# Attention on pairs of heads in the two row halves of the array, with q and k in two fp32r parts

## The diff under test

q and k are split into two fp32r parts, not three bf16 parts: the values go high by high, low by high and high by low, 48 rows. Two heads are taken as a pair, head e in rows 64e to 64e+47, its maxima (two parts) in rows 64e+48 and 64e+49. A unit x is a pair and half of the queries, again with 16 steps and as many 128x512 blocks as before; neighbouring matmuls of pS and of pM take the two heads in turn. The third part's work in `qkv` goes: one subtraction on DVE and one conversion on ACT for each of the 32 items. The maxima are turned by four fp32 transposes and go to the rows of q straight from on-chip memory. Loads are for a pair, in two buffers instead of four. The diff, cut to its core:

```diff
@@ -39,13 +39,18 @@
 EPS = 1e-5
 NH = B * H
 KT = T // P
-PARTS = 3
-SPLIT = 6
-QROWS = SPLIT * DH
+PARTS = 2
+QROWS = 3 * DH
 MROWS = QROWS + PARTS
+SIDE = 64
+PAIRS = NH // 2
+UNITS = 2 * PAIRS
+HT2 = T // 2 // P
 LEAD = 5
-HEADS = 4
-LOADS = 12 * 16
+BUFS = 2
+CYCLE = 2 * BUFS
+LOADS = 8 * 16
+MROW_LOADS = 2 * 16
 EARLY = 4
 FT = 4
 HT = P // DH
...
@@ -943,17 +947,26 @@
         def load_parts(sp, n, dq, dk, sm):
-            for s in range(2):
-                at = 0
-                for part, copies in ((0, 3), (1, 2), (2, 1)):
-                    rows = slice((s * SPLIT + at) * HALF, (s * SPLIT + at + copies) * HALF)
-                    view = qk_parts.rearrange("(b w g a s h d) t -> w s b g h a d t", b=B, w=2, g=FT // 2, a=PARTS, s=2, h=HT)
-                    at_head = (bass.ds(n // H, 1), bass.ds((n // HT) % 2, 1), bass.ds(n % HT, 1))
-                    qs = view[(0, s) + at_head + (part,)].rearrange("b g h d t -> (b g h d) t")
-                    ks = view[(1, s) + at_head + (slice(0, copies),)].rearrange("b g h a d t -> (b g h) a d t")
-                    sp.dma_start(dq[rows, :], qs.unsqueeze(0).to_broadcast([copies, HALF, T])).then_inc(sm, 16)
-                    sp.dma_start(dk[rows, :], ks[0]).then_inc(sm, 16)
-                    at += copies
+            view = qk_parts.rearrange("(b w g as h d) t -> w b g as h d t", b=B, w=2, g=FT // 2, h=HT, d=HALF)
+            b, g = n // (H // 2), (n // (HT // 2)) % 2
+            for e in range(2):
+                at_head = (bass.ds(b, 1), bass.ds(g, 1))
+                h = bass.ds((n % (HT // 2)) * 2 + e, 1)
+                r = SIDE * e
+                qs = view[(0,) + at_head + (slice(None), h)].rearrange("b g as h d t -> (b g as h) d t")
+                ks = view[(1,) + at_head + (slice(None), h)].rearrange("b g as h d t -> (b g as h) d t")
+                sp.dma_start(dq[r:r + 2 * DH, :].bitcast(F32), qs).then_inc(sm, 16)
+                sp.dma_start(dk[r:r + DH, :].bitcast(F32), ks[0:2]).then_inc(sm, 16)
+                sp.dma_start(dq[r + 2 * DH:r + QROWS, :].bitcast(F32), qs[0:2]).then_inc(sm, 16)
+                sp.dma_start(dk[r + DH:r + QROWS, :].bitcast(F32), ks).then_inc(sm, 16)
+        def max_scores(pe, bank, q, k, half, s):
+            e, j, t = s % 2, (s // 2) % 4, half * HT2 + s // 8
+            r = SIDE * e
+            return nc.tensor.matmul(bank, q[r:r + QROWS, t * P:(t + 1) * P], k[r:r + QROWS, j * CHUNK:(j + 1) * CHUNK],
+                                    start=True, stop=True)
...
+                spl = [sb(scope, f"spl{r}", [P, PARTS, CHUNK], F32R) for r in range(RING)]
...
                     for s in range(4 * EARLY):
-                        t, j = divmod(s, 4)
                         wait(pe, m_reduced, s - 1)
-                        nc.tensor.matmul(pQ[:, s % 2, :], hq0[0:QROWS, t * P:(t + 1) * P], hk0[0:QROWS, j * CHUNK:(j + 1) * CHUNK],
-                                         start=True, stop=True).then_inc(m_scored, 1)
+                        max_scores(pe, pQ[:, s % 2, :], hq0, hk0, 0, s).then_inc(m_scored, 1)
...
@@ -1068,23 +1074,19 @@
                             if k % FT == 3 and not (last and k >= FT):
                                 evacuate(2 * i + k // FT + 1, 1 - k // FT)
                             high(n, k % RING, 2 * i + k // RING)
-                            if not (isinstance(i, int) and i == 0 and k < LAG):
-                                middle(n - LAG, (k - LAG) % RING)
                     pair_loop(act, None, lambda: evacuate(0, 0), body, NCH // 2)
-                    total = ITEMS * (NCH // 2)
-                    for n in range(total - LAG, total):
-                        middle(n, n % RING)
                 @block.gpsimd
                 def _(pool):
                     def add(n, k):
                         pool.wait_ge(q_read, n + 1)
-                        wait(pool, rem_made, n - RING + 1)
+                        wait(pool, hi, n - RING + 1)
+                        wait(pool, low, n - RING + 1)
                         nc.gpsimd.tensor_tensor(out=tr[k % RING][:], in0=ta[k % 2][:], in1=tb[k % 2][:], op=ALU.add).then_inc(summed, 1)
                     def lowest(n, r):
-                        pool.wait_ge(mid, n + 1)
-                        nc.gpsimd.tensor_tensor(out=spl[r][:, 2, :], in0=rem[r][:], in1=spl[r][:, 1, :], op=ALU.subtract).then_inc(low, 1)
+                        pool.wait_ge(hi, n + 1)
+                        nc.gpsimd.tensor_tensor(out=spl[r][:, 1, :], in0=tr[r][:], in1=spl[r][:, 0, :], op=ALU.subtract).then_inc(low, 1)
...
-                            if not (isinstance(i, int) and i == 0 and k < LAG + 1):
-                                lowest(n - LAG - 1, (k - LAG - 1) % RING)
-                    pair_loop(pool, None, lambda: norm_rstd(pool, nb, 0, 0), body, NCH // 2)
+                            if not (isinstance(i, int) and i == 0 and k < LAG):
+                                lowest(n - LAG, (k - LAG) % RING)
+                    def head():
+                        nc.gpsimd.memset(hk0[32:SIDE, :].bitcast(F32), 1.0).then_inc(half_set, 1)
+                        nc.gpsimd.memset(hk0[SIDE + 32:P, :].bitcast(F32), 1.0).then_inc(ones_set, 1)
+                        pool.wait_ge(ones_set, 1)
+                        pool.wait_ge(half_set, 1)
+                        norm_rstd(pool, nb, 0, 0)
...
@@ -1145,8 +1149,6 @@
                             rope(n, k, 2 * (i % 2) + q)
                             if f == 1 and more:
                                 norm_apply(dve, nb, c + 1, 1 - q)
-                            if not (isinstance(i, int) and i == 0 and k < LAG):
-                                remainder(n - LAG, (k - LAG) % RING)
                             if f in (1, 2):
                                 g = f - 1
                                 dve.wait_ge(v_made, 2 * c + g + 1)
...
-                hq = [hq0] + [sb(scope, f"hq{r}", [MROWS, T], BF16) for r in range(1, HEADS)]
-                hk = [hk0] + [sb(scope, f"hk{r}", [MROWS, T], BF16) for r in range(1, HEADS)]
+                hq = [hq0] + [sb(scope, f"hq{r}", [P, T], F32R) for r in range(1, BUFS)]
+                hk = [hk0] + [sb(scope, f"hk{r}", [P, T], F32R) for r in range(1, BUFS)]
                 RING = 4
-                pt = [sb(scope, f"pt{r}", [P, T]) for r in range(RING)]
-                vh = [sb(scope, f"vh{q}", [P, KT, 32]) for q in range(2)]
-                mx4 = [mx40, sb(scope, "mx41", [P, KT, 4])]
-                mx = sb(scope, "mx", [P, KT])
-                ma = sb(scope, "ma", [P, 3, KT])
-                mp = sb(scope, "mp", [P, PARTS, 32], BF16)
-                mt = sb(scope, "mt", [P, PARTS, 32], BF16)
+                pt = [sb(scope, f"pt{r}", [P, 2, 2, CHUNK]) for r in range(RING)]
+                vh = [sb(scope, f"vh{q}", [P, KT, 2, 32]) for q in range(2)]
+                mx4 = [mx40, sb(scope, "mx41", [P, 4 * KT])]
+                mx = sb(scope, "mx", [P, 2, HT2])
+                mp = sb(scope, "mp", [P, 2, PARTS, HT2], F32R)
+                mt = sb(scope, "mt", [32, P])
                 oe = [sb(scope, f"oe{q}", [P, CHUNK]) for q in range(2)]
                 den = sb(scope, "den0", [P, H * T // P])
                 pS = ps(scope, "pS", [P, 2, 2, CHUNK])
...
-                    def max_to_rows(h, r):
+                    def max_to_rows(x, r):
+                        f = r % 2
+                        sp.wait_ge(m_turned, x + 1)
+                        for e in range(2):
+                            row = SIDE * e + QROWS
+                            dst = hq[r // 2][row:row + PARTS, f * (T // 2):(f + 1) * (T // 2)].bitcast(F32)
+                            at = e * PARTS * HT2
+                            sp.dma_start(dst, mt[at:at + PARTS * HT2, :]).then_inc(m_rows[f], 16)
+                    def body(x, r):
                         q = r % 2
-                        sp.wait_ge(m_turned, h + 1)
-                        sp.dma_start(max_rows[q], mt[:].rearrange("p a i -> p (a i)")).then_inc(max_stored, 16)
-                        sp.wait_ge(max_stored, 16 * (h + 1))
-                        src = max_rows[q].rearrange("(b j) (a i) -> a j b i", b=4, a=PARTS)[:, 0:KT]
-                        for a in range(PARTS):
-                            sp.dma_start(hq[r][QROWS + a:QROWS + a + 1, :].rearrange("o (j b i) -> o j b i", j=KT, b=4),
-                                         src[a:a + 1]).then_inc(m_rows[q], 16)
...
+                        elif r % 2 == 0 and not (isinstance(x, int) and x == 0) and exists(x + 2):
+                            sp.wait_ge(scored, HALFS * x)
+                            nxt = (r // 2 + 1) % BUFS
+                            load_parts(sp, x // 2 + 1, hq[nxt], hk[nxt], hd_loaded[nxt])
...
+                        if exists(x + 1):
+                            max_to_rows(x + 1, (r + 1) % CYCLE)
+                    def store(x, r):
+                        f = r % 2
```

(168 more changed lines are left out.)

116 lines of the change are left out of this document (37 added, 79 removed).

## The computation

```python
def _L0_attn_ref(x, w_qkv, b_qkv, w_proj, b_proj, sin, cos):
    qkv = (x @ w_qkv + b_qkv).reshape(b, n, 3, H, DH).transpose(2, 0, 3, 1, 4)
    q, k, v = (qkv[0], qkv[1], qkv[2])
    prefix = n - sin.shape[-2]
    q = jnp.concatenate([q[:, :, :prefix, :], _rope_apply(q[:, :, prefix:, :], sin, cos)], axis=-2)
    k = jnp.concatenate([k[:, :, :prefix, :], _rope_apply(k[:, :, prefix:, :], sin, cos)], axis=-2)
    attn = jnp.einsum('bhqd,bhkd->bhqk', q, k) * scale
    attn = jax.nn.softmax(attn, axis=-1)
    out = jnp.einsum('bhqk,bhkd->bhqd', attn, v)
    out = out.transpose(0, 2, 1, 3).reshape(b, n, c)
    return out @ w_proj + b_proj
x = x + 0.5 * _L0_ffn_ref(_layernorm(x), ...)
x = x + _L0_attn_ref(_layernorm(x), ...)
x = x + 0.5 * _L0_ffn_ref(_layernorm(x), ...)
```

## The kernel as it stood

| | |
|---|---|
| time, median of 3 | 2551.67 us (2549.53 to 2551.92) |
| span of the profiled execution | 2551.1 us |
| PE busy in the span | 2248.4 us (88%) |
| DVE busy in the span | 1984.1 us (78%) |
| ACT busy in the span | 1277.1 us (50%) |
| POOL busy in the span | 555.0 us (22%) |
| pM reduction on DVE (L1381), 2032 of them | 1287.3 us busy, 167.5 us idle before them |
| exponentials on ACT (L1367), 1024 of them | 996.3 us busy, 482.2 us idle before them |

### Its profile

How to read it: one execution, slowest core, us unless ns; L and a number is a source line. 1 busy time by engine, 2 the same in 40 slices (tenths; PEclk the granted TensorE clock), 3 DMA queues, 4 the chain that set the end, 5 groups by cost and what they waited for, 6 DMA issues and landing times. The chain is left out here.

```text
span 2551.1 us, 40380 instructions
## 1 busy us (share of the span) xinstructions
PE 2248.4 (88%) x12753; PEld 1108.3 (43%) x12753; DVE 1984.1 (78%) x3678; ACT 1277.1 (50%) x1365; POOL 555.0 (22%) x629
## 2 busy tenths in 40 slices
PE   4289996677999999999999999999999996639998
PEld 4289995331222322222322222232232224539997
DVE  5467665888988888888888888888888845746765
ACT  2132221221566666666666666666676682222222
POOL 5634432663000000000000000000000002634443
PEclk9999998885999999999999999999999997769998
DMA  7534344222000100001001001000010012414442
GB/s 259 180 100 112 87 113 125 68 81 86 25 23 19 35 18 27 26 19 33 21 19 35 18 21 33 18 28 25 18 33 22 6 44 96 172 60 113 112 94 39
DMA packets 118870, 157.17 MB, mean 62 GB/s; under 512 B 28964, under 2 KB 94820, under 8 KB 118628
## 3 DMA queue, kind: packets, MB, share of 16 engines
q1 hardware_dynamic: 98564, 120.83, 14.6%
q0 software_dynamic: 17664, 27.41, 5.6%
q10 hardware_dynamic: 2464, 6.60, 0.7%
HBM read 94.55 MB, written 64.44 MB: 62 GB/s over the span
## 5 line engine op out<-in xcount | busy, mean ns | idle before, releaser
L1381 DVE TENSOR_REDUCE mx<-pM 128x1 f32<-128x512 f32 x2032 | 1287.3, 686 | 167.5 <-PE pM L1298 163.8
L1367 ACT ACTIVATE pt<-pS 128x1024 f32<-128x1024 f32 x1024 | 996.3, 1021 | 482.2 <-PE pS L1305 480.9
L1298 PE MATMUL pM<-hk,hq 96*128 96x512 bf16 x2032 | 717.4, 390 | 7.2 <-DVE mx L1381 1.6
L1305 PE MATMUL pS<-hq,hk 99*128 99x512 bf16 x2048 | 612.3, 381 | 14.4 <-issue 13.2
L1316 PE MATMUL pOv<-pt,vh 128*32 128x512 f32 x4096 | 548.4, 608 | 0.7 <-ACT pt L1367 0.7
L1298 PEld LDWEIGHTS pM<-hk,hq 96*128 96x128 bf16 x2032 | 196.5, 97 | 644.3 <-DVE mx L1381 464.5
L1305 PEld LDWEIGHTS pS<-hq,hk 99*128 99x128 bf16 x2048 | 197.2, 98 | 212.8 <-ACT pt L1367 25.3
L850 ACT ACTIVATE hfe<-pHe,b1ce 128x640 f32<-128x640 f32 x128 | 101.7, 795 | 351.5 <-PE pHe L801 187.4
L1423 POOL TENSOR_SCALAR ma<-mx 128x16 f32<-128x16 f32 x32 | 8.1, 255 | 987.2 <-DVE mx L1389 987.2
L1316 PEld LDWEIGHTS pOv<-pt,vh 128*32 128x32 f32 x4096 | 80.8, 108 | 219.9 <-issue 203.2
L573 POOL DMA_INDIRECT slots<-rowsr,destr x128 | 126.4, 987 | 50.3 <-issue 37.1
(11 more groups left out here) (162 smaller groups left out, 2834.9 us busy)
## 6 DMA issues: line engine op xcount, KB each, us to landing
W<-L_ffn_w SPq DMA_DIRECT2D x32, 1024.0 KB, 7.8
qk_parts<-spl SPq DMA_DIRECT2D x32, 384.0 KB, 2.5
XEe<-slots SPq DMA_DIRECT2D x16, 645.0 KB, 4.3
attn<-oe SPq DMA_DIRECT2D x32, 256.0 KB
hq<-qk_parts SPq DMA_DIRECT2D x64, 96.0 KB
hk<-qk_parts SPq DMA_DIRECT2D x64, 96.0 KB
slots<-empty ACTq DMA_DIRECT2D x8, 645.0 KB, 11.2
XR<-L_attn_x SPq DMA_DIRECT2D x8, 512.0 KB, 5.5
```

Source lines behind the costliest of these rows:

```text
L1298: nc.tensor.matmul(pM[:, bank[s], :], hq[r][0:QROWS, t * P:(t + 1) * P], hk[r][0:QROWS, j * CHUNK:(j + 1) * CHUNK], start=True, stop=True) ...
L1305: ins = nc.tensor.matmul(pS[:, g, j, :], hk[r][:, u * P:(u + 1) * P], hq[r][:, (2 * g + j) * CHUNK:(2 * g + j + 1) * CHUNK], start=True, s ...
L1367: nc.scalar.activation(pt[u % RING][:, g * 1024:(g + 1) * 1024], pS[:, g], ACT.Exp, scale=DH ** -0.5).then_inc(exped, 1)
L1381: nc.vector.tensor_reduce(out=mx4[q][:, t, j:j + 1], in_=pM[:, bank[s], :], axis=AX.X, op=ALU.max).then_inc(m_reduced, 1)
```

## On the chip

The kernel now needs 2.2% less time.

The changed kernel takes 2495.46 us (2489.07 to 2499.26, 4 runs) against 2551.27 us before (4 runs): ratio 0.9779, 95% interval 0.9764 to 0.9794, or 56 us less. The forecast was 115 us less.

What follows compares the result with a forecast made beforehand. PE bounds attention before, DVE's reductions after: 1300 us plus 35 small work and 15 waits gives 1350, 100 less; the stage ahead saves 15. 2552 - 100 - 15 = 2437 us, range 2395 to 2545.

Steps and rivals of the forecast that it cites:

- PE's sum: Attention, each step: eight paired blocks in some 0.9 us plus the pO group's about 1.0, PE at about 1.9 us.
- DVE's four reductions: Attention, each step: the four maxima reductions, unchanged by the edit, take DVE 2.54 us.
- the limit then passes to DVE: Attention: with PE at about 1.9 us, DVE's reductions set 2.54 us a step, 1300 us instead of about 1452.
- A second step of the forecast: Attention blocks on PE: an fp32r block of 512 columns, weights hidden, takes about 0.22 us, no more than a bf16 block.
- pairs run together: Attention on PE: neighbouring blocks of the two heads overlap, eight in some 0.9 us; otherwise steps stay at 2.84 us or more.
- the stage ahead: Before attention: DVE drops 0.80 us for each of 32 items, 26 us; POOL chain and stores give some back, 15 net.
- Small terms: Attention, once in each of 32 units: a small reduction and four transposes, about 1.1 us, 35 us in all.
- The danger named was the clock: Attention: waiting for DVE brings half of it to clock 0.50, those steps take 3.7 us, mean 3.15, about 2700 us.
- waits that it did not name: Attention: some 15 us of remaining waits, added on top of DVE's 1300 us.

## Review

### Why the gain was half of what was forecast

**Main cause: a loop through the three banks of the maxima scores and around the values' product, not DVE's own pace, sets the new step.** The forecast took PE's sum (about 1.9 us a step) and DVE's four reductions (2.54 us) and let the longer of the two set the step. Neither does. In the trace after, the step of 2.70 us is the reduction of the fourth maxima block 0.61, the signal 0.14, the third maxima block 0.42, the values' product 1.00, the fourth maxima block and its signal 0.53. The runs show it. Changing nothing else, one more block of 0.24 us in this path took the kernel from 2495 to 2606 us and the step from 2.70 to 2.93, while the same block outside it cost 8 us and left the step at 2.70. With two banks instead of three one reduction more lies in the path, and the step became 3.30 us, the kernel 2814 us. And at half clock, where the changed kernel's step is 4.16 us, the values' product in bf16 fills 0.55 us instead of 1.86 and the step is 2.85: both fell by 1.31 us.

**The step that failed** is "the limit then passes to DVE". The steps gained 71 us (512 times 2.835 less 2.697) where 152 were counted. DVE could do four reductions in 2.40 us (0.60 us each, back to back), so even the 2.54 taken from the row was too long for its pace; the profile shows it idle for 0.21 us in every step, waiting for PE. A second step of the forecast failed with it: an fp32r block was to cost no more than a bf16 block, with its weights hidden. Around the values' product it costs more: from the third maxima block to that product it is 0.42 us against 0.31 in bf16, and from the fourth block to its reduction 0.53 against 0.43, 0.21 us a step. With the old lengths the loop would take 2.49 us, an estimate from the same rows, and would have stayed under the 2.54 forecast. The weight loads, 0.18 us each against 0.10, can account for 0.16 of the 0.21; that they are the cause is not shown, as no run took them away.

**Right: pairs run together.** Blocks of the two heads start within 3 ns of each other in the trace, and PE, which was full before, now waits for DVE in each step. The size was off: the forecast scaled 0.12 us for 256 columns to 0.22 for 512, where the row gives 0.24, and counted 0.9 us for the eight blocks. In the trace seven of them take about 1.04 us and the eighth, which follows a wait for DVE and stands alone before the values' product, 0.42. With the 1.00 us of that product, PE's work in a step is about 2.46 us, not 1.9. The Trainium skill ("TensorE: Matmul & The Clock Gate", "Why this matters for your kernels") has matmuls in distinct row groups run concurrently, with starts at most 4 ns apart; this trace agrees. With all blocks put into one half of the rows they ran singly, 0.43 us apart at half clock, and the kernel took 3889 us; at full clock the step can only be estimated, at half of its 5.57 us, 2.79.

**Right: the stage ahead.** Dropping a subtraction of 0.80 us on DVE for each of 32 items was to free 26 us, of which some would be given back, 15 us net. DVE is free for the maxima 26.8 us earlier and then waits 9.37 us for PE, which waits for the load of k; the maxima start 17 us earlier.

**Small terms.** Once a unit, the small reduction and four transposes were to add 1.1 us; they lengthen a unit by 0.8 us, and what stood there before had already cost 0.3, so 15 us net instead of 35. The turns of the loop over units and the slow start cost 18 us more than before. Part of these 18 us is the clock: at each of five turns the engines stall, and then the granted clock stays at 0.50 for 7 to 14 us, 51 us in all against 14 before. What makes the stall itself (DVE had 4.73 us put down to issue at one) wasn't tried. The forecast had 15 us for waits that it did not name, so that the two sizes are near each other is luck.

**The danger named was the clock, and the change stays clear of it in the steady steps only.** The forecast said that waiting for DVE might bring the clock to half, and put that at about 2700 us; by its own terms it is nearer 2750, as the 50 us of small terms were left out. In steady steps it is granted 1.00. But with the values' product in bf16 it was 0.50 throughout attention and the kernel took 2559 us where about 2365 had been expected at full clock. That waiting for DVE was the reason is not shown: two more blocks a step outside the loop brought PE to 394 of 400 us busy, and the clock stayed at 0.50 (2836 us). So whether DVE alone would set a step of 2.40 us at full clock stays open.

### What to carry to other kernels

Before saying that the limit passes to the next engine, follow one buffer around: release, the work queued in order ahead of its next use, the next use, release. Where a long operation that shares the array stands in that path, its whole length counts once a round, whatever the busy shares are: here the 1.00 us of the values' product in a step of 2.70. A change that lets operations overlap gains nothing in the part of the round where they don't; here that part even grew by 0.21 us, and all of it counted.

### What the runs showed of the hardware that was not expected

The granted clock did not go with PE's busy time. With two banks PE was busy 332 of 400 us and granted 0.97; with all blocks in one row half it was busy 399.78 of 400 us and granted 0.50; with the values' product in bf16 and two filler blocks 394 of 400 us, also 0.50. The changed kernel came into attention at half and left it at 649 us; the three kernels at half (these two and the one with the product in bf16 alone) came in at half too and stayed there to its end. The Trainium skill ("TensorE: Matmul & The Clock Gate", Part 1, "What's actually happening") says that the clock is set by how busy PE has been recently; as PE's busy time is counted here, these runs disagree. What made the difference, no run here separates.
